# Splitting the support on Pool, the first Relu ahead of two copies, an even lead for chunk 0, and later residuals

### Which function is being tuned?

```python
support = input @ weight                      # 4096 x 64
mask = (adj != 0)                             # 4096 x 4096
rank = cumsum(mask, axis=1)
deg = rank[:, -1:]
k = minimum(deg, 100)
pos = rank - (deg - k)
w = mask * where(pos > 0, 0.5 ** (k - pos), 0.0)
out = layernorm(x + (w @ support + bias))     # over 64 features
```

### What was edited?

The splitting of groups 1 to 4 is taken out of VectorE's loop over the steps and put on Pool, ahead of Pool's work for the norm; group 0 stays on VectorE. ScalarE runs the Relu of step 0 before it copies out the support of groups 2 and 3. The order of the steps becomes four rounds over all chunks, then chunk 0 at every third step until it is done; chunk 0 ends at step 100 in place of 98, and its copy, turn and square come two steps later. Residuals run at steps 64, 74, 84 and 94 in place of 40, 52, 64 and 76. There are 12 warming products in place of 14.

```diff
--- before.py
+++ after.py
@@ -15,12 +15,15 @@
             steps.append((left[c], c))
             left[c] -= 1
 
-    for n in range(12):
+    for n in range(4):
         take(0, 1, 2, 3)
-    for n in range(10):
-        take(0, 1, 0, 2, 3)
+    other = 0
     while left[0] >= 0:
-        take(0, 1, 2, 3)
+        take(0, 1 + other % 3, 1 + (other + 1) % 3)
+        other += 2
+    while other % 3:
+        take(1 + other % 3)
+        other += 1
     while left[1] >= 0:
         take(1, 2, 3)
     assert left == [-1] * 4
@@ -71,9 +74,9 @@
     WRING = 8
     LAG = 2
     H = C // 2
-    WARM = 14
+    WARM = 12
     SINGLES = STEPS - 8
-    COPY0, TURN0, SQUARE0 = 104, 108, 111
+    COPY0, TURN0, SQUARE0 = 106, 110, 113
     sched = _schedule(NB)
     pieces = _pieces(STEPS)
     final = [max(s for s in range(STEPS) if sched[s][1] == c) for c in range(CH)]
@@ -82,8 +85,8 @@
         if b < NB - 1:
             before[s] = max(e for e in range(s) if sched[e][1] == c)
             after[before[s]] = s
-    assert final == [98, 129, 130, 131]
-    RES0, RES_STEP = 40, 12
+    assert final == [100, 129, 130, 131]
+    RES0, RES_STEP = 64, 10
     LSB = 128
     TAG = 2 ** 14
     SELF = TAG - LSB
@@ -238,6 +241,18 @@
             pool.wait_ge(ident_done, 1)
             gp.affine_select(out=ident[:], in_=ident[:], compare_op=ALU.not_equal, fill=1.0, base=0,
                              pattern=[[-1, P]], channel_multiplier=1).then_inc(ident_done, 1)
+            for g in range(1, len(GROUPS)):
+                lo, hi = GROUPS[g]
+                pool.wait_ge(support_out, (1, 2, 4, 5, 3)[g])
+                for n in range(5):
+                    if n > 0:
+                        pool.wait_ge(split[g], n)
+                    src = support if n < 2 else rest
+                    if n % 2 == 0:
+                        gp.tensor_copy(parts[:, lo:hi, :, n // 2, :], src[:, lo:hi]).then_inc(split[g], 1)
+                    else:
+                        gp.tensor_tensor(rest[:, lo:hi], src[:, lo:hi], parts[:, lo:hi, :, n // 2, :],
+                                         ALU.subtract).then_inc(split[g], 1)
             pool.wait_ge(mhalf_done, 2)
             pool.wait_ge(squared, 1)
             for n in range(6):
@@ -378,6 +393,7 @@
             support_copy(4, bits[:, 1, 0:2 * D], 3)
             act.wait_ge(biased, 1)
             nc.scalar.copy(bias_c[:], bits[:, 1, H:H + 1]).then_inc(bias_out, 1)
+            weigh(0)
             support_copy(2, sums[:, 1], 4)
             support_copy(3, sums[:, 0], 5)
             def square(c):
@@ -385,7 +401,7 @@
                 nc.scalar.activation(sq[:, c * TC:(c + 1) * TC, :].rearrange("p (n h) d -> p n h d", h=2), h_ps[c],
                                      ACT.Square).then_inc(squared, 1)
 
-            for s in range(STEPS):
+            for s in range(1, STEPS):
                 weigh(s)
                 if s == SQUARE0:
                     square(0)
@@ -435,18 +451,18 @@
                 v.tensor_scalar(marks[s // 2 % MRING][0:1, lo:lo + C].bitcast(i16), weights[e % WRING][0:1, :], CARRY_MAX, None,
                                 ALU.min).then_inc(carried, 1)
 
-            def split_step(g, n):
-                lo, hi = GROUPS[g]
+            def split_step(n):
+                lo, hi = GROUPS[0]
                 if n == 0:
-                    dve.wait_ge(support_out, (1, 2, 4, 5, 3)[g])
+                    dve.wait_ge(support_out, 1)
                 else:
-                    dve.wait_ge(split[g], n)
+                    dve.wait_ge(split[0], n)
                 src = support if n < 2 else rest
                 if n % 2 == 0:
-                    v.tensor_copy(parts[:, lo:hi, :, n // 2, :], src[:, lo:hi]).then_inc(split[g], 1)
+                    v.tensor_copy(parts[:, lo:hi, :, n // 2, :], src[:, lo:hi]).then_inc(split[0], 1)
                 else:
                     v.tensor_tensor(rest[:, lo:hi], src[:, lo:hi], parts[:, lo:hi, :, n // 2, :],
-                                    ALU.subtract).then_inc(split[g], 1)
+                                    ALU.subtract).then_inc(split[0], 1)
 
             v.memset(warm[:], 0.0).then_inc(warm_zero, 1)
             for n in range(2):
@@ -463,7 +479,7 @@
             for c in range(CH):
                 mark_last(c)
             for n in range(5):
-                split_step(0, n)
+                split_step(n)
             def copy(c):
                 dve.wait_ge(multiplied, final[c] + 1)
                 v.tensor_scalar(hT[:, c], sums[:, c], bias_c[:, 0:1], None, ALU.add).then_inc(copied, 1)
@@ -487,15 +503,6 @@
                 mark(s, 2)
                 carry(s)
                 carry(s + 1)
-                n = s // 2
-                if 4 <= n < 9:
-                    split_step(1, n - 4)
-                if 9 <= n < 14:
-                    split_step(2, n - 9)
-                if 14 <= n < 19:
-                    split_step(3, n - 14)
-                if 19 <= n < 24:
-                    split_step(4, n - 19)
                 if s == 24:
                     dve.wait_ge(bias_out, 1)
                 if s == COPY0:
```

### What does the profiler show before the change?

How to read it: one execution, slowest core, us unless ns; L and a number is a source line. 1 busy time by engine, 2 the same in 40 slices (tenths; PEclk the granted TensorE clock), 3 DMA queues, 4 the chain that set the end, 5 groups by cost and what they waited for, 6 DMA issues and landing times.

```text
span 181.6 us, 3784 instructions
## 1 busy us (share of the span) xinstructions
PE 166.9 (92%) x1402; PEld 81.9 (45%) x1402; DVE 146.9 (81%) x246; ACT 152.0 (84%) x154; POOL 14.7 (8%) x34
## 2 busy tenths in 40 slices
PE   7979989999999999999999999999899999999920
PEld 2656634444444355344534434444355444555520
DVE  4887889999998887768796785789699979989682
ACT  3279978888988599779969959989799989999852
POOL 6000000000000000000000000000000008930040
PEclk9999999999999999999999999999999999999995
DMA  5999999999999999999999999999999999993105
GB/s 189 428 438 440 415 440 426 413 433 422 437 410 440 426 419 433 429 420 422 437 426 419 437 422 429 422 433 426 424 424 429 406 426 416 404 411 121 58 2 173
DMA packets 7441, 70.04 MB, mean 386 GB/s; under 512 B 768, under 2 KB 1792, under 8 KB 3200
## 3 DMA queue, kind: packets, MB, share of 16 engines
q1 hardware_dynamic: 7152, 69.55, 91.3%
q10 hardware_dynamic: 272, 0.26, 0.4%
HBM read 68.76 MB, written 1.05 MB: 384 GB/s over the span
## 4 chain that ended last, share of the span: by engine, by line
PE 54%; DMA 24%; DVE 11%; ACT 4%; issue 2%; SPq 2%; DVEq 0%
PE sums L308 29%; DMA adj_sb<-in_adj_dram 24%; PE bits L289 21%; DVE marks L427 6%; PE sums L272 4%; ACT weights L371 3%; DVE marks L435 2%; DVE ss L474 1%; SPq L199 1%; DVE rest L448 1%; PE sums L318 1%; DVE hT L469 0%; DVE y L481 0%; ACT sq L385 0%; DVEq L101 0%
## 5 line engine op out<-in xcount | busy, mean ns | idle before, releaser
L371 ACT ACTIVATE weights<-bits,start 128x1024 int16<-128x1024 f32 x128 | 138.9, 1110 | 15.7 <-PE bits L289 14.0
L308 PE MATMUL sums<-weights,parts 128*64 128x512 bf16 x792 | 107.4, 379 | 0.0
L289 PE MATMUL bits<-marks,rule 128*64 128x512 bf16 x528 | 80.2, 382 | 5.7 <-DVE marks L435 4.1
L427 DVE TENSOR_SCALAR marks<-adj_sb 128x2048 bf16<-128x2048 f32 (+1 forms) x68 | 78.1, 1148 | 4.0 <-issue 3.4
L435 DVE TENSOR_SCALAR marks<-weights 1x1024 int16<-1x1024 int16 x128 | 49.8, 417 | 21.6 <-ACT weights L371 14.6
L308 PEld LDWEIGHTS sums<-weights,parts 128*64 128x64 bf16 x792 | 45.7, 110 | 39.8
L289 PEld LDWEIGHTS bits<-marks,rule 128*64 128x64 bf16 x528 | 27.3, 110 | 45.3 <-DVE marks L435 20.8
L247 POOL TENSOR_TENSOR sq<-sq 128x256 f32<-128x256 f32 (+5 forms) x6 | 6.5, 1078 | 146.5 <-ACT sq L385 146.1
L360 ACT ACTIVATE support<-sums,scale 128x512 f32<-128x512 f32 x4 | 2.7, 687 | 6.5 <-PE sums L266 6.5
L272 PE MATMUL sums<-xT_sb,centre 128*64 128x512 f32 x16 | 7.5, 1029 | 0.0
L324 PE MATMUL bits<-warm 128*128 128x512 bf16 x14 | 5.5, 572 | 1.2 <-DVE warm L451 1.2
(11 more groups left out here) (53 smaller groups left out, 27.3 us busy)
## 6 DMA issues: line engine op xcount, KB each, us to landing
adj_sb<-in_adj_dram SPq DMA_DIRECT2D x27, 2048.0 KB, 20.7
adj_sb<-in_adj_dram SPq DMA_DIRECT2D x6, 1024.0 KB, 20.0
adj_sb<-in_adj_dram SPq DMA_DIRECT2D x8, 512.0 KB, 20.2
out_dram<-y SPq DMA_DIRECT2D x3, 256.0 KB, 2.2
xT_sb<-in_xwb_dram SPq DMA_DIRECT2D x1, 571.5 KB, 5.5
xT_sb<-in_xwb_dram SPq DMA_DIRECT2D x1, 526.0 KB, 3.7
last_sb<-in_adj_last_dram SPq DMA_DIRECT2D x1, 512.0 KB, 4.5
out_dram<-y ACTq DMA_DIRECT2D x1, 256.0 KB, 2.8
```

The lines of the kernel that those rows point to most:

```text
L289: last = mm(bits[rows, s % 2, lo:lo + H], rule[:, rows], marks[s // 2 % MRING][:, m:m + H], start=True, stop=True)
L308: last = mm(sums[h * D:(h + 1) * D, c], parts[:, k, u, a], w[:, h * H:(h + 1) * H], start=(b == NB - 1 and a == 0), stop=(b == 0 and a == ...
L371: nc.scalar.activation(weights[s % WRING][:, 0:width], bits[:, s % 2, 0:width], ACT.Relu, bias=b0[:, 0:1]).then_inc(weighed, 1)
L427: v.tensor_scalar(marks[s // 2 % MRING][:, lo:lo + size * C], adj_sb[:, slot:slot + size].rearrange("p s e -> p (s e)"), 0.0, None, ALU.no ...
```

### How long did it take before?

| | |
|---|---|
| timed, median of 3 | 183.59 us (183.47 to 183.6) |
| profiled execution: its own time, its span | 183.34 us, 181.6 us |
| busy: PE, ACT, DVE, POOL | 166.9, 152.0, 146.9, 14.7 us |
| loads of the matrix: 16 DMA engines' share of the span | 91.3% |
| weigh on ScalarE, one step (L371) | 1110 ns |
| mark on VectorE, two steps (L427); carry, one step (L435) | 1148 ns; 417 ns |
| split copies (L446): 10 of 15, those from rest; first subtractions (L448): 5; second: 5 | 3.7, 3.0, 3.0 us busy |
| one residual, four products (L272), in the chain of waits | 1.71 us |
| distance of two products in the chain of waits near the end | 1.08 us |

### What did the forecast say?

The prediction took the adjacency matrix stream to bound the kernel, at 1.238 us a step. Of at most 0.9 us of lag at the end, later residuals and chunk 0 work left a 0.2 us gain: 183.4 us, range 182.6 to 184.5.

### Faster or slower?

The edit hardly moved the run time (+0.33%).

The changed kernel took 184.07 us (median of 9 runs, 183.86 to 184.44) against 183.53 us for the kernel before on the same chip (9 runs): ratio of the means 1.0033, 95% interval 1.0022 to 1.0043. It is slower by 0.54 us between the medians.

What follows compares the result with a forecast made beforehand.

Steps and rivals of the forecast that it cites:

- What can be won is the lag at the end: End of the matrix stream: step 131 should land near 166.9 us and is marked at 167.83 us, at most 0.9 us.
- The stream bounds the kernel, and no DMA starts sooner: Adjacency matrix stream: 1.238 us a step against TensorE's 1.08 and ScalarE's 1.11 us; the change starts no DMA sooner.
- The first Relu: On ScalarE: the change starts it some 2 us earlier, where the data come late anyway.
- The even lead: Chunk 0: the change evens out its lead, where the data come late anyway; no size of its own given.
- Some 8.9 us leave VectorE; it and Pool wait for each other, and the stream's room absorbs it: Splitting of groups 1 to 4: 8.9 of 11.6 us leave VectorE; the stream's free 0.13 us a step absorbs mutual waits.
- The strongest way to be slower: late residuals and the shifted turn leave a lag: Last step: lag of 2 us instead of 0.9 us, giving 184.7 us; chance of slower by over 0.2%: 0.24.
- A gain of 0.2 us: Whole kernel: what is left of at most 0.9 us at the end after later residuals and chunk 0 work.

### Why was the prediction right or wrong?

The forecast was 183.4 us, likeliest a little faster or no change; the kernel came out at 184.07 us, 0.33% slower (interval 0.22 to 0.43%). The direction was wrong. That the time lies inside the stated range of 182.6 to 184.5 us is luck: no term of the prediction stood for what made the kernel slower.

The main cause lies outside the profiled span. With its 20 instructions more, Pool's program needs one more 8 KB load of instructions, and this load starts 1.0 us behind the end of the span. That the closing part of Pool's program waits for it there is inferred, as no instruction behind the span is in the trace. The time less the span rises from 1.74 to 2.19 us, 0.45 us of the 0.54 us lost; the load itself takes 0.4 us; the remaining 0.1 us is within what the spans scatter. Moving the splitting to Pool, and nothing else, gave 184.06 us; everything else of the change gave 183.50 us. With 40 idle memsets more on Pool in the changed kernel the load came near 44 us, inside the span, and the time fell to 183.44 us with the time less the span at 1.75 us. So it is the place of the load that costs, and not the splitting on Pool. What decides that place is open: 20 idle memsets on Pool in the kernel before brought a load at 154 us, where it cost nothing that can be measured.

On this the Trainium skill ("Runtime: NRT & Kernel Launch", section "Instruction fetch mechanics") says that an engine fetches its next page of instructions while it executes the current one and that the cost of a boundary is "mostly hidden". The traces agree for loads inside the span (one more load at 154 us with 20 memsets on Pool: 183.65 us against 183.55 us, no difference that can be measured). They differ for a load behind the end, which cost 0.45 us. The page gives 16 KiB a block; the queue that brought Pool's load moved 0.05 MB in 6 loads, 8 KB each.

Point by point:

- **"What can be won is the lag at the end", at most 0.9 us, of which 0.2 us were left as the gain.** This is the step that failed. The sum went over the stretches of the span alone and, without a reason, took the time outside it as fixed. That time rose from 1.74 to 2.19 us. The missing term of 0.45 us is larger than the 0.2 us of gain.
- **The stream bounds the kernel, and no DMA starts sooner.** Right. The rate stayed at 428 GB/s in 30 to 50 us and 412 GB/s in 150 to 160 us (427 and 411 before). The piece of step 40 was marked at 57.69 us against 57.65 us. The first Relu came 3.5 us earlier (8.49 against 11.99 us), where the prediction put some 2 us, but the fifth came 1.6 us later (17.69 against 16.06 us), and none of this reached step 40. VectorE's waits for data rose from 3.4 to 11.7 us. That is mostly the work of the new order: with the order, the residuals and the late work of chunk 0 changed alone they were 10.4 us, with the splitting moved alone 4.8 us. The even lead shortened VectorE's waits for ScalarE ahead of the carries (the running counts put into row 0), from 14.6 us to 6.1 us when these parts were changed alone, and the stream took up what it freed.
- **Some 8.9 us leave VectorE; it and Pool wait for each other, and the stream's room absorbs it.** The waits are there and did not reach the end, but the 8.9 us did not leave: VectorE was busy 146.9 us before, 146.9 us with the splitting moved alone and 147.5 us in the changed kernel. VectorE's carries between 9 and 48 us and its own split operations slowed down, first before, then after the change:

```profile
L435 DVE TENSOR_SCALAR marks<-weights 1x1024 int16<-1x1024 int16 x28 | 10.7, 412 | 2.6 <-ACT weights L371 1.1
L448 DVE TENSOR_TENSOR rest<-support,parts 128x512 f32<-128x512 f32 x4 | 2.7, 678 | 0.0
```

```profile
L451 DVE TENSOR_SCALAR marks<-weights 1x1024 int16<-1x1024 int16 x28 | 15.1, 570 | 1.6
...
L464 DVE TENSOR_TENSOR rest<-support,parts 128x512 f32<-128x512 f32 x1 | 1.5, 1528 | 0.0
```

  The carries alone gave back 15.1 - 10.7 = 4.4 us of the 8.9 us. A carry touches one partition and took 570 in place of 412 ns; a subtraction 1528 in place of 678 ns. The Trainium skill ("SBUF — State Buffer", section "SBUF: two separate sides") describes the port pair that VectorE and Pool share as an exclusive lock, which a Pool operation and some kinds of VectorE operation hold for the whole instruction while the other engine waits. The lengthening on both sides agrees with that (0.85 us more for a subtraction on VectorE; on Pool 0.37 or 1.96 us for copies of the same size); no run here shows the lock itself. None of it reached the end: the span of the move alone was 181.9 us, as before.
- **The strongest way to be slower: late residuals and the shifted turn leave a lag.** Wrong as a cause. The new order with the late residuals and the late copy, turn and square of chunk 0 took 183.53 us alone, ratio 0.9994 (0.9985 to 1.0003). The last mark came at 168.00 us there, 168.10 us after the change, 167.83 us before: 0.2 to 0.3 us later in single executions, within the scatter of the spans (181.6 to 182.3 us in 25 runs of the kernel before).
- **A gain of 0.2 us.** Not shown for the change as it stands. Without the late load it may be there: 0.9990 (0.9982 to 0.9999) with the splitting on VectorE and 0.9991 (0.9982 to 1.0000) with it on Pool, about 0.1 us, at the edge of the intervals.

### What carries over to other kernels?

Before an operation is moved off a busy engine, see whether that engine ends anything, and whether the engine that takes the work slows it: here the stream set the pace (427 GB/s before, 428 GB/s after), and VectorE was busy as long without the splitting as with it (146.9 us). When idle time on an engine grows, ask a run of each part which part did it. For differences below half a per cent compare the time less the span as well as the span, and look for instruction loads behind the end: here 20 instructions more on Pool brought one there and 40 idle ones more took it away (2.19 against 1.75 us outside the span). A control that adds idle instructions to the same engine tells such an effect from the work itself.

### What was not expected of the hardware?

- Moving 13 of 17 blocks of the splitting to Pool took nothing off VectorE's busy time (146.9 us in both), mostly since its other operations took longer beside Pool: with this part changed alone a carry took 587 in place of 412 ns between 9 and 48 us, and a subtraction 979 in place of 678 ns.
- Forty idle memsets on Pool made the changed kernel 0.63 us faster (184.07 to 183.44 us), by moving an 8 KB load from behind the end to 44 us.
- Eight subtractions on Pool in the kernel before raised the time less span by 0.24 us (1.74 to 1.98 us, in all of five runs) with no load behind the end, and the span by 0.7 us. Why is open.
- 108 memsets of one column on VectorE, spread over 27 pairs of steps, lengthened the span by 0.8 us (181.8 to 182.6 us), although VectorE still waited 13.7 us between 66 and 140 us. Why isn't shown.
